# Sparse attention in a macaron block: the score mask added by TensorE in 16-bit, one maximum operation for a duo, the exponential read from the score bank

### What is the reference?

```python
I = jnp.where(local, inf, relu-indexer scores); _, idx = top_k(I, 96)
scores = (einsum(q_c, k_c[idx]) + einsum(q_r, key_r)) * scale     # scale = (64 + 32) ** -0.5
attn = softmax(scores)                                            # over the 96 picked keys, 8 heads
out = einsum(attn, value[idx]) @ W_out
```

### What does the change do?

The mask is copied once to 16-bit, with a 16-bit identity. For each duo two more matrix products (identity times mask, 208 columns) write the mask into the two score banks, and the score products add to it. The scale moves into the copies of the turned queries. One VectorE operation takes the negated maxima of both halves, and ScalarE's exponential reads the banks. The next duo's score products, and the value product, now wait for the exponential where they waited for the maximum. The timetable of all engines is another one (not shown), and the warm transposes are 619 in 85 slots instead of 767 in 103. The list of duos whose rows are gathered by GpSimd is the same.

```diff
-        sm = sb("sm", [P, 2, 2, SW])
+        masks = sb("masks", [P, 2, SW], BF16)
+        ident_b = sb("ident_b", [P, P], BF16)
         nmx = sb("nmx", [P, 2, 2])
         den = sb("den", [P, 2, 2])
         rden = sb("rden", [P, 2, 2])
...
             "iscore", "irelu", "isum", "top", "topi", "idx_T", "idx_done", "picked", "hot_eq", "hot_p", "split",
             "qproj", "q_ab", "q_ex", "q_lnd", "q_c", "q_mud", "q_rm", "qrow_done", "qT_p", "qT_done",
             "keysT_p", "keysT_done", "cwin_p", "cwin_done",
-            "g_rm", "g_done", "kT_p", "kT_done", "score", "smax", "prob", "rdend", "prob_n",
+            "g_rm", "g_done", "kT_p", "kT_done", "score", "smax", "masks", "prob", "rdend", "prob_n",
             "prT_p", "prT_done", "value", "o_done")}
 
         block = ctx.enter_context(nc.Block())
...
                     for e in range(2):
                         src = ps_i[v][e * KD:(e + 1) * KD, :].rearrange("k (d q g f) -> k q d g f", d=ND, q=2, g=GROUP)
                         for par in range(2):
-                            last = nc.scalar.copy(qT[par * KD:(par + 1) * KD, r, v, :, :, e, :], src[:, par])
+                            last = nc.scalar.activation(qT[par * KD:(par + 1) * KD, r, v, :, :, e, :], src[:, par], ACT.Copy, scale=SCALE)
                     last.then_inc(R["qT_done"], 1)
                 return part
 
...
                     act.wait_ge(R["rdend"], k - 1)
                     act.wait_ge(R["prT_p"], k - 1)
                 for q in range(2):
-                    last = nc.scalar.activation(pr[:, k % 2, q, :], sm[:, k % 2, q, :], ACT.Exp, bias=nmx[:, k % 2, q:q + 1],
-                                                scale=-1.0, accum_out=den[:, k % 2, q:q + 1])
+                    last = nc.scalar.activation(pr[:, k % 2, q, :], ps_s[q][:, 0:SW], ACT.Exp, bias=nmx[:, k % 2, q:q + 1],
+                                                accum_out=den[:, k % 2, q:q + 1])
                 last.then_inc(R["prob"], 1)
 
             def weigh(n, d):
...
                     dve.wait_ge(R["trig_s"], 7 + 2 * j)
                 nc.vector.tensor_copy(trig[:, :, 1, :], trig[:, :, 0, :])
                 nc.vector.tensor_scalar(trig[:, :, 3, :], trig[:, :, 2, :], -1.0, None, ALU.mult).then_inc(R["trig_done"], 1)
+                nc.vector.tensor_copy(masks[:, :, :].rearrange("p a b -> p (a b)"), cst[:, C_MS:C_MS + 2 * SW])
+                nc.vector.tensor_copy(ident_b[:, :], ident).then_inc(R["masks"], 1)
 
             def stat(k, n):
+                if n:
+                    dve.wait_ge(R["xn" + k], n)
                 nc.vector.bn_stats(stats[k][:, :], xs[:, n, :]).then_inc(R["st" + k], 1)
                 dve.wait_ge(R["st" + k], n + 1)
                 nc.vector.bn_aggr(mv[k][:, :], stats[k][:, :]).then_inc(R["mv" + k], 1)
...
 
             def statm(n):
                 dve.wait_ge(R["x1"], n + 1)
-                if n:
-                    dve.wait_ge(R["xnm"], n)
                 stat("m", n)
 
             def krow_rot(n):
...
                 if k > 1:
 
                     dve.wait_ge(R["prob"], k - 1)
-                for q in range(2):
-                    first = n % TPB == 0 and 2 * d + q < LW // QUAD
-                    m = cst[:, C_MS0:C_MS0 + SW] if first else cst[:, C_MS:C_MS + SW]
-                    last = nc.vector.tensor_tensor_reduce(sm[:, k % 2, q, :], ps_s[q][:, 0:SW], m, -SCALE, 3.0e38, ALU.add,
-                                                          ALU.min, nmx[:, k % 2, q:q + 1])
-                last.then_inc(R["smax"], 1)
+                nc.vector.tensor_reduce(nmx[:, k % 2, :], ps_ss[:, :, 0:SW], mybir.AxisListType.X, ALU.max,
+                                        negate=True).then_inc(R["smax"], 1)
 
             def turn(n, d):
                 k = n * ND + d
...
                 if k > 1:
                     pe.wait_ge(R["o_done"], k - 1)
                 if k:
-                    pe.wait_ge(R["smax"], k)
+                    pe.wait_ge(R["prob"], k)
+                else:
+                    pe.wait_ge(R["masks"], 1)
+                for q in range(2):
+                    m = int(n % TPB == 0 and 2 * d + q < LW // QUAD)
+                    nc.tensor.matmul(ps_s[q][:, 0:SW], ident_b[:, :], masks[:, m, :], start=True, stop=False, skip_group_check=True)
                 for q in range(2):
                     half = slice(q * KD, (q + 1) * KD)
                     a = window(n, 2 * d + q)
                     nc.tensor.matmul(ps_s[q][:, SC:SW], qT[half, r, 1, d].rearrange("k g e f -> k (g e f)"),
-                                     keysT[half, r, a:a + WIN], start=True, stop=True)
+                                     keysT[half, r, a:a + WIN], start=False, stop=True, skip_group_check=True)
                 for q in range(2):
                     half = slice(q * KD, (q + 1) * KD)
                     for g in range(GROUP):
                         last = nc.tensor.matmul(
                             ps_s[q][g * SEL:(g + 1) * SEL, 0:SC],
                             qT[half, r, 0, d, g].rearrange("k e f -> k (e f)"),
-                            kT[half, k % 2, g * P:(g + 1) * P], start=True, stop=True)
+                            kT[half, k % 2, g * P:(g + 1) * P], start=False, stop=True, skip_group_check=True)
                 last.then_inc(R["score"], 1)
 
             def turn(n, d):
...
                 pe.wait_ge(R["prT_done"], k + 1)
                 pe.wait_ge(R["cwin_done"], n + 1)
 
-                pe.wait_ge(R["smax"], min(k + 2, ND * TILES))
+                pe.wait_ge(R["prob"], min(k + 2, ND * TILES))
                 if k == ND * TILES - 1:
 
                     pe.wait_ge(R["o_done"], k)
```

More of the change, by code:

```diff
@@ L125 @@
     "PE": {
-        "warm": [(0, 2, 4, 6, 8, 15, 17, 27, 29, 31, 34, 43, 46, 50, 52, 55, 64, 69, 73, 77, 80, 88, 97, 102, 104, 107, 109, 114, 126, 139, 152, 164, 168, 170, 172, 174, 176, 179, 187, 206, 208, 210, 215, 217, 244, 246, 248, 250, 252, 256, 285, 295, 311, 326, 330, 333, 335, 339, 356, 358, 361, 363, 366, 373, 375, 400, 406, 412, 415, 452, 454, 463, 466, 487, 489, 491, 493, 498, 500, 503, 505, 524, 526, 528, 534, 536, 538, 542, 555, 575, 581, 601, 609, 618, 627, 629, 648, 651, 653, 656, 658, 660, 662)],
+        "warm": [(0, 2, 4, 6, 8, 15, 17, 28, 30, 33, 42, 45, 47, 50, 52, 55, 64, 68, 76, 79, 96, 98, 100, 103, 105, 134, 157, 159, 166, 168, 170, 173, 199, 206, 236, 238, 240, 242, 244, 251, 284, 318, 321, 345, 347, 349, 351, 354, 392, 394, 396, 407, 427, 436, 447, 465, 472, 474, 478, 490, 507, 509, 511, 513, 515, 517, 520, 525, 547, 549, 551, 553, 555, 557, 566, 576, 593, 613, 622, 632, 636, 638, 640, 642, 644)],
@@ L127 @@
         "ffn_w": [(1,)],
-        "norm1": [(3, 11, 18, 35, 47, 110, 136, 201, 232, 263, 299, 336, 377, 436, 476, 517)],
-        "gate1": [(5, 13, 24, 38, 56, 121, 142, 203, 241, 268, 304, 343, 385, 440, 480, 519)],
+        "norm1": [(3, 11, 18, 34, 48, 109, 136, 187, 214, 245, 282, 324, 367, 419, 449, 492)],
+        "gate1": [(5, 13, 24, 37, 56, 117, 140, 193, 218, 249, 287, 328, 371, 423, 457, 498)],
         "latent": [(7,)],
         "products": [(9,)],
-        "hid1": [(10, 20, 36, 49, 71, 137, 154, 207, 247, 274, 310, 354, 397, 445, 485, 525)],
+        "hid1": [(10, 20, 35, 49, 73, 127, 153, 198, 228, 258, 296, 337, 382, 429, 467, 508)],
@@ L133 @@
         "fold": [(12,)],
-        "normm": [(14, 33, 54, 78, 106, 144, 185, 219, 259, 298, 332, 367, 419, 459, 504, 539)],
-        "proj": [(16, 37, 57, 81, 111, 146, 188, 224, 271, 306, 341, 386, 427, 467, 506, 553)],
[4 rows of a table removed]
-        "query": [(25, 44, 66, 89, 124, 160, 198, 240, 288, 323, 351, 396, 439, 482, 520, 568)],
-        "keysT": [(26, 45, 65, 91, 120, 162, 199, 239, 287, 322, 352, 403, 438, 481, 521, 570)],
-        "cwin": [(28, 48, 68, 101, 141, 178, 218, 264, 297, 334, 380, 421, 458, 499, 546, 578)],
@@ L143 @@
[L143 to L146, removed]
[3 rows of a table removed]
-        "score": [(70, 119, 149, 184, 228, 272, 305, 350, 392, 425, 464, 518, 552, 582, 608, 630),
[3 rows of a table removed]
-        "turn": [(86, 127, 158, 202, 237, 279, 314, 359, 401, 441, 478, 527, 560, 588, 615, 636),
[3 rows of a table removed]
@@ L158 @@
-        "value": [(92, 130, 165, 205, 242, 284, 319, 365, 405, 443, 483, 532, 566, 591, 617, 638),
[3 rows of a table removed]
-        "mix": [(161, 209, 249, 277, 312, 360, 402, 447, 488, 530, 561, 590, 606, 624, 642, 657)],
[3 rows of a table removed]
+        "normm": [(14, 32, 53, 77, 102, 138, 172, 205, 255, 293, 323, 353, 399, 437, 483, 522)],
+        "proj": [(16, 36, 57, 80, 107, 146, 180, 219, 265, 299, 327, 370, 409, 450, 489, 531)],
[4 rows of a table added]
+        "keysT": [(25, 44, 66, 90, 122, 154, 195, 233, 283, 316, 340, 380, 421, 460, 501, 546)],
+        "query": [(26, 43, 65, 89, 121, 155, 191, 230, 279, 314, 338, 381, 422, 461, 503, 545)],
@@ new lines @@
```

(81 more changed lines are left out.)

### Where does the old version spend its time?

The page is one execution under the profiler, slowest core; times in us unless marked ns, Lnnn a source line. Parts: engine busy times, 40 slices in busy tenths (PEclk is TensorE's granted clock), DMA queues, the critical chain, the costliest instruction groups (busy, mean ns, idle before and its releaser), DMA issues.

```text
span 581.3 us, 19815 instructions
## 1 busy us (share of the span) xinstructions
PE 517.6 (89%) x7631; PEld 396.2 (68%) x7631; DVE 468.3 (81%) x1454; ACT 418.9 (72%) x1338; POOL 370.2 (64%) x380
## 2 busy tenths in 40 slices
PE   5988989988999898898889999989999899699886
PEld 4577657666767668777666767676876766577675
DVE  2579899997979889787879899898998967965552
ACT  4466886879695791888795887959677397488861
POOL 0000577777777777777777776757777777777700
PEclk9599999999999999997999999999999999899999
DMA  5211221111111111132141212111111111111100
GB/s 141 79 41 39 56 65 28 30 27 30 28 29 33 25 35 29 30 68 70 30 106 30 66 35 60 31 26 30 32 27 36 27 28 33 28 33 34 33 12 10
DMA packets 32877, 23.66 MB, mean 41 GB/s; under 512 B 16656, under 2 KB 26512, under 8 KB 32784
## 3 DMA queue, kind: packets, MB, share of 16 engines
q0 software_dynamic: 12032, 12.34, 9.8%
q1 hardware_dynamic: 20064, 9.79, 6.4%
q10 hardware_dynamic: 688, 0.27, 0.2%
HBM read 20.74 MB, written 1.63 MB: 38 GB/s over the span
## 4 chain that ended last, share of the span: by engine, by line
DVE 30%; PE 24%; ACT 16%; POOL 15%; issue 11%; DMA 2%; SPq 2%; DVEq 0%; ACTq 0%; POOLq 0%
POOL gath L621 15%; DVE idx L987 5%; DVE top L985 4%; DVE isc L996 4%; PE ps_f L1387 4%; DVE isc L955 3%; PE ps_i L1246 3%; PE ps_f L1212 3%; ACT qT L768 3%; PE ps_f L1218 2%; DVE sm L1104 2%; ACT pr L805 2%; ACT pr L814 2%; DVE f_gu L910 2%; PE ps_ss L1337 2%
## 5 line engine op out<-in xcount | busy, mean ns | idle before, releaser
L621 POOL DMA_INDIRECT gath<-key_table,idxT x376 | 370.0, 984 | 182.4 <-issue 120.7
L1246 PE MATMUL ps_i<-kiT,qiT 128*128 128x512 f32 (+5 forms) x192 | 69.8, 480 | 5.1 <-ACT kiT L710 3.1
L814 ACT ACTIVATE pr<-pr,rden 128x208 f32<-128x208 f32 x128 | 52.6, 461 | 25.9 <-DVE rden L1114 25.7
L805 ACT ACTIVATE pr<-sm,nmx 128x208 f32<-128x208 f32 x128 | 58.9, 464 | 13.2 <-DVE nmx L1104 12.8
L1397 PE MATMUL ps_tp<-cst 128*128 128x128 f32 x395 | 54.4, 283 | 2.8 <-DMA cst<-in_shape_constants 2.8
L768 ACT COPY qT<-ps_i 64x256 f32<-64x256 f32 x128 | 46.9, 366 | 12.2 <-PE ps_i L1271 10.8
L1397 PE MATMUL ps_f<-cst 128*128 128x128 f32 x361 | 49.5, 277 | 0.0
L1104 DVE CUSTOM_DVE_ANT_0 sm<-ps_ss,cst 128x208 f32<-128x208 f32 x128 | 42.5, 369 | 8.5 <-PE ps_ss L1337 8.3
L1397 PEld LDWEIGHTS ps_tp<-cst 128*128 128x128 f32 x395 | 45.8, 145 | 4.8 <-DMA cst<-in_shape_constants 2.8
L786 ACT COPY kT<-ps_tk 128x512 f32<-128x512 f32 x64 | 37.5, 585 | 16.0 <-PE ps_ss L1337 11.1
L1246 PEld LDWEIGHTS ps_i<-kiT,qiT 128*128 128x128 f32 x192 | 29.9, 189 | 27.3 <-ACT pos_s L727 8.5
(11 more groups left out here) (159 smaller groups left out, 1190.6 us busy)
## 6 DMA issues: line engine op xcount, KB each, us to landing
gath<-key_table,idxT POOLq DMA_INDIRECT x376, 2.4
early<-picks_scratch SPq DMA_DIRECT2D x8, 512.0 KB
gath<-key_table SPq DMA_DIRECT2D x8, 128.0 KB
out<-xs SPq DMA_DIRECT2D x64, 16.0 KB
cst<-in_shape_constants SPq DMA_DIRECT2D x1, 596.0 KB, 4.6
xs<-in_L_attn_x SPq DMA_DIRECT2D x4, 128.0 KB, 3.1
key_table<-rows SPq DMA_DIRECT2D x16, 32.0 KB, 1.8
xs<-in_L_attn_x SPq DMA_DIRECT2D x4, 80.0 KB, 2.1
```

Of the source, the lines that this page charges most:

```text
L621: pool.indirect_dma_start(gath[:, n % RING, slot(g), :], None, table[0:(n + 1) * P, :], bass.IndirectOffsetOnAxis(ap=idxT[:, n % RING, g:g ...
L805: last = nc.scalar.activation(pr[:, k % 2, q, :], sm[:, k % 2, q, :], ACT.Exp, bias=nmx[:, k % 2, q:q + 1], scale=-1.0, accum_out=den[:, k ...
L814: last = nc.scalar.activation(pr[:, k % 2, q, :], pr[:, k % 2, q, :], ACT.Copy, scale=rden[:, k % 2, q:q + 1])
L1246: nc.tensor.matmul(ps_i[1 - e][:, 0:w], qiT[:, h, :], kiT[:, b, a:a + w], start=True, stop=True).then_inc(R["iscore"], 1)
```

### How long did it take before?

| what | value |
|---|---|
| median time | 586.38 us |
| profiled execution, its own time | 583.09 us |
| its span | 581.3 us |
| PE, DVE, ACT, POOL busy | 517.6, 468.3, 418.9, 370.2 us |
| granted TensorE clock, mean | 0.975 |
| warm transposes in the records (L1397) | 756, 103.9 us |
| mask, scale and maximum (L1104) | 128, mean 369 ns |
| exponential from SBUF, 208 columns (L805) | 128, mean 464 ns |
| copy of 256 columns from a PSUM bank (L823), one | 0.35 to 0.37 us |
| chain that ended last | DVE 30%, PE 24%, ACT 16%, POOL 15%, issue 11% |
| time in the chain of line L1104 | 2.0% |

### What did the forecast say?

The prediction took GpSimd's unbroken gathers as the bound, with VectorE the fullest engine beside it. From 586.4 us it took 2 (VectorE) and 1 (ScalarE), with 0 to 1 lost in waits: 584 us, range 576 to 590.5.

### Did it help?

The edit cost 2.0% of the run time.

The changed kernel takes 600.68 us (median of 4 runs, 592.95 to 603.64) against 586.18 us of the kernel before (4 runs): a ratio of 1.0202, 95% interval 1.0162 to 1.0242, so 11.8 us slower by the ratio (9.5 to 14.2) and 14.5 us by the medians. The profiled execution took 603.64 us and is a slow run, over 1.5% above the fastest of the four, which the ratio leaves out and the median counts. What is concluded from its trace is seen in at least one other kernel's trace too.

A forecast was written before the change was run, and what follows sets the result against it.

The forecast's parts named there:

- GpSimd gathers without a break: GpSimd's 376 gathers, 62.14 to 552.83 us, were said to bound the kernel for 490.7 us, untouched by the change.
- the pause between two of them: Idle time between consecutive GpSimd gathers, put at 120.7 of the 490.7 us, beside 370.0 us busy.
- One maximum of 416 columns instead of two of 208: VectorE's part for a duo: 0.51 instead of 0.59 us, saving 0.08 us in each of 64 duos, about 5 us.
- each engine's share of the chain: VectorE 30%, ScalarE 16%: savings of about 5 and 6 us were to give back some 2 and 1 us.
- The exponential from the bank: On ScalarE, each about 0.05 us shorter; 128 of them save 6 us of ScalarE, 1 us of the chain.
- The mask products: On TensorE, 128 added products of 208 columns, estimated at 0.1 us each, 13 us.
- mostly in gaps: TensorE's added 13 us of products and dropped 20 us of warm transposes were both said to lie mostly in idle gaps.
- the sum: The whole kernel's time: 586.4 - 2 - 1, with some 0 to 1 us lost again in waits, is 584 us.
- The failed step, first half: The new timetable of all engines: no term in the forecast beyond 148 warm transposes less, some 20 us of TensorE.
- The failed step, second half: Score and value products on TensorE wait about 1 us longer each, for the exponential; this was said to mostly hide.
- this slack: A duo takes about 7.7 us; its loop of score, maximum, exponential and value was put at 6 us.
- The strongest counter-case: In-order TensorE waits for exponentials, 0.1 us in 64 duos, feeding VectorE late: costs 6 us, ends at 590; no own chance.

The follow-up runs named there:

- switched orders: Three kernels, old arithmetic and waits, old timetable up to the end of tile 1, 7 or 11, then the new one: 599.64, 590.81, 588.54 us.

### Why was the prediction wrong?

The main cause of the loss, 14.5 us by the medians and 11.8 us by the ratio of 1.0202, is the new order of the parts on the engines. Put alone under the old arithmetic and the old waits it takes 598.24 us against 586.43, which is 11.8 us by the medians and 9.6 by the ratio. In the old order the new waits are dear: the two changed waits alone, in the old order, cost 37 us (623.38 against 586.43), and added to the new order they cost 0.3 to 1.9 us (599.5 against 587.36). So the change buys off a loss of 37 us with a loss of 10 to 12 us, for operations that give nothing measurable: in the old order the whole change took 625.6 us, 2.2 us more than its waits alone.

Point by point, against the forecast of 584 us:

- "GpSimd gathers without a break", and this bounds the kernel: wrong. The unchanged 376 gathers took 501.1 us from first to last start, not 489.8, with one pause of 11.85 us without indices. The trace of before already had two distances of 3.44 and 5.50 us between gathers where 1.25 is usual, and GpSimd started behind them 0.74 us after VectorE had finished a set of indices (at 353.04 and 388.34 us). The prediction counted them into "the pause between two of them"; they were the sign that VectorE's top-k feeds GpSimd only just in time there, so a delay of VectorE shows up.
- One maximum of 416 columns instead of two of 208, put at 0.51 us instead of 0.59: right, 0.50 us. VectorE's busy time fell by 2.9 us. The prediction turned the savings of VectorE and ScalarE into 2 and 1 us of time by each engine's share of the chain; nothing of the 3 us could be seen, as the 2.2 us above show.
- The exponential from the bank, put at 0.05 us shorter: right in kind, 433 ns instead of 464, 0.03 us (its scale argument went with it). The Trainium skill, page "VectorE: DVE Perf Modes", section "The TRN2 errata — SBUF-src ops pay a fixed extra latency per instruction", says that ScalarE pays a larger fixed part when its source is in SBUF (224 cycles against 172 from PSUM, at 1.2 GHz), an estimated 43 ns by that page; the trace agrees in direction, with 31 ns.
- The mask products, put at 0.1 us each, with no row behind the figure, and "mostly in gaps": they took 0.14 us, and added alone in the old order they cost 4.5 us (590.96 against 586.43), where the sum had nothing for them.
- The failed step, first half: the new timetable stood in the sum at nothing. It was counted only by its 148 warm transposes less and otherwise taken as free, and no reason was given. It costs 11.8 us by the medians. Most of that is made in tiles 2 to 7, where the new order costs 8.8 us: with the old order up to the end of tile 1 and the new one behind it the kernel took 599.64 us, up to the end of tile 7 590.81 us. One place there can be seen in the trace of after: TensorE stands 4.80 us for the last feed-forward step on VectorE, which comes behind one round of a top-k more than in the kernel before. But VectorE, by its busy time, falls back mainly elsewhere: with the new order from tile 2 on, against the new order from tile 8 on, it does 0.7 us less from 120 to 200 us, 3.6 us less from 200 to 220 us, right behind the stop, and 6.3 us less from 280 to 300 us.
- The failed step, second half: each score and value product waits about 1 us longer, which "mostly hides" because the duo's loop, put at 6 us with no row behind it, is shorter than the 7.7 us that a duo takes. In the new order the waits did mostly hide, 0.3 to 1.9 us, but for another reason than this slack: in the old order, with the same slack, they cost 37 us. The slack compared averages. TensorE takes its parts in the order of the timetable, and in the old order the value product stood for the exponential in 31 of 64 duos, 37.9 us in all, 0.6 us for each duo of the kernel. The strongest counter-case had this mechanism, at 0.1 us a duo and 6 us in all; for the old order its size was off by six, and for the changed kernel it is not what cost the time.

Why the value product can't simply go without that wait: the Trainium skill, page "PSUM — Partial Sum Buffer", section "PSUM bank collisions raise a hardware error", says that two engines at one bank and quadrant at the same time raise an error and aren't held back, whatever columns they touch. The value product writes other columns of the banks that the exponential reads. No run here shows such a collision.

What stays open is how the new order loses its time, place by place: no kernel with one place mended was run, neither the stop at 190 us nor the stretch from 280 to 300 us. That the new order was laid out to hide the waits, and not by chance, isn't shown either; another order that hides them for less wasn't tried. The switched orders also mix the parts around the joint, and their kernel before took 585.11 us, with 14.5 us up to the 599.64 where the bare new order had 11.8 against its own; so the shares of 8.8, 2.3 and 3.4 us are good to a few us, and the middle one may be nothing.

### What carries over to other kernels?

When an operation reads a PSUM bank straight instead of a copy in SBUF, everything that writes the bank has to wait until that later reader is done; here this moved the waits from the maximum to the exponential and cost 37 us in the old order. Before dropping such a copy, look at what else writes the bank, and where in its engine's order that writer stands, not at the mean slack of the loop. When a change comes with a new order of work, time the order alone under the old arithmetic, and the change alone in the old order; a third run, with the new waits alone, told here that the single operations were innocent (625.6 against 623.38 us). When an engine looks continuously busy (GpSimd's gathers), look for the few distances that are longer than the rest before calling it the bound; those few say who feeds it. And when a pause is to explain a loss, look for it in the kernel before as well: ScalarE's 5.45 us behind a top-k stand against 7.64 us behind the same top-k before.

### What did the runs show of the hardware?

- Two waits moved from one semaphore to another, with no operation added, cost 37 us of 586, twice the 18 us that all 128 mask products take.
- 208 columns in 16-bit with a 128-column weight load took 0.14 us per product from start to start in pairs (two in 0.28 us), longer than the 0.12 us of a warm 128-column float32 transpose in a series (8 of them span 1.09 us in the kernel before, and one takes 0.27 us in the page's mean: (1.09 - 0.27) / 7).
- The mean granted clock did not decide the time. The changed kernel's runs of 600.28 and 601.09 us had a mean granted clock of 0.974, as the 0.975 of the kernel before in its profile; the kernel with the mask products in the new order had 0.971 at 598.08 us. Within a stretch it did fall after TensorE had stood: after 4.80 us without work it was 0.50, the 1.2 GHz level, from 194 to 198 us, where the kernel before had 1.00.
- The changed kernel's four runs spread over 10.7 us (592.95 to 603.64), those of the kernel before over 2.4 us. All kernels that follow the new order through tiles 2 to 7 spread by 6 to 11 us, those that follow the old order there by 1 to 6 us. What makes single runs of the new order some us faster wasn't looked into.
